# Four batch loops written out, the batch state kept in its store, and semaphores cleared ahead of the output transfers

### What is the reference?

```python
h = _L0_tok_ref(x, ...)                          # strided convolution over time
h = h + _L0_attn_ref(_layernorm(h), ...)         # selective scan
h = h + _L0_ffn_ref(_layernorm(h), ...)          # heads with experts, causal softmax
h = h + _L1_attn_ref(_layernorm(h), ...)         # low-rank attention and an MLP
h = h + _L1_ffn_ref(_layernorm(h), ...)          # causal attention, 8 experts, 2 chosen
h = h + _L2_attn_ref(_layernorm(h), ...)         # softmax attention
h = h + _L2_ffn_ref(_layernorm(h), ...)          # tree of 255 nodes
h = h + _L3_attn_ref(_layernorm(h), ...)         # scan forward and backward
h = h + _L3_ffn_ref(_layernorm(h), ...)          # 8 experts, 2 chosen
return h
```

### What was edited?

The four loops become Python loops, so every engine's program holds each iteration's instructions in sequence. Channels (the counters of a producer and a consumer) are now per batch. `h` is gone: `of_batch(h_all)` takes its place, and `of_batch(sx_all)` that of one use of `fx`, so the copies between them go. A `drain` follows the wait for `go`. The fill at the end of an iteration is shorter, that at the start of the third and fourth part longer. In the fourth part SyncE clears and releases first and then issues the batch's output transfers, and `h_done` is gone.

```diff
-            if name not in channels:
-                channels[name] = Channel(S(name + "_full"), S(name + "_free"), slots)
-            return channels[name]
+            key = batch[0], name
+            if key not in channels:
+                channels[key] = Channel(S(name + "_full"), S(name + "_free"), slots)
+            return channels[key]
+
+        def batches():
+
+            for batch[0] in range(NIT):
+                yield batch[0]
+
+        def of_batch(z):
+            return z[:, batch[0] * T:(batch[0] + 1) * T, :]
...
-            dve_norm(dve, h[:, :, :], Xs, T, D, 1e-5, "sx").then_inc(S("sx_normed"), 1)
-            dve.tensor_copy(h_all[:, bass.ds(it * T, T), :], h[:, :, :])
+            dve_norm(dve, of_batch(h_all), Xs, T, D, 1e-5, "sx").then_inc(S("sx_normed"), 1)
...
-                dve.tensor_tensor(fx[:, tiles(b), :], tok(ps, D), bt(P("f0_hlb_bc"), TB), ALU.add).then_inc(Y.free, 1)
-            dve.drain()
-            dve.tensor_copy(sx_all[:, bass.ds(it * T, T), :], fx[:, :, :])
+                dve.tensor_tensor(of_batch(sx_all)[:, tiles(b), :], tok(ps, D), bt(P("f0_hlb_bc"), TB), ALU.add).then_inc(Y.free, 1)
             dve.drain()
...
-            pe_turn(pe, A, fx, D, "f0_sx")
+            pe_turn(pe, A, of_batch(sx_all), D, None)
...
-            dve.tensor_copy(fx[:, :, :], sx_all[:, bass.ds(it * T, T), :])
-            dve.drain().then_inc(S("f0_sx"), 1)
-
-            dve.tensor_scalar(pad0[:, :, :], fx[:, :, :], 0.0, None, ALU.not_equal)
+            dve.tensor_scalar(pad0[:, :, :], of_batch(sx_all), 0.0, None, ALU.not_equal)
...
-            pe_fill(pe, 1.2, 0)
+            pe_fill(pe, 3.0, 0)
             pe_turn(pe, A, xn, D, "f1_normed")
...
-            pe_fill(pe, 2.9, 0)
+            pe_fill(pe, 5.0, 0)
             pe_turn(pe, A, xn, D, "a3_normed")
...
             e.wait_ge(go, at)
+            e.drain()
...
-            with pe.Fori(0, NIT) as it:
+            for it in batches():
                 conv_pe(pe, it)
...
-                part_over(pe, it + 1, (4.0,))
+                part_over(pe, it + 1, (0.8,))
...
-                part_over(pe, it + (NIT + 1), (5.0,))
+                part_over(pe, it + (NIT + 1), (0.8,))
...
-                part_over(pe, it + (2 * NIT + 1), (15.5, 1))
+                part_over(pe, it + (2 * NIT + 1), (5.5, 1))
...
-                part_over(pe, it + (3 * NIT + 1), (5.5, 0))
+                part_over(pe, it + (3 * NIT + 1), (0.8, 0))
...
-            with dve.Fori(0, NIT) as it:
-                dve.tensor_copy(h[:, :, :], h_all[:, bass.ds(it * T, T), :])
-                dve.drain()
+            for it in batches():
                 scan3_dve(dve)
                 ffn3_dve(dve)
-                dve.tensor_copy(h_all[:, bass.ds(it * T, T), :], h[:, :, :])
-                dve.drain().then_inc(S("h_done"), 1)
                 part_over(dve, it + (3 * NIT + 1))
...
-            with sp.Fori(0, NIT) as it:
-                sp.wait_ge(S("h_done"), 1)
-                dst = out[bass.ds(it, 1), :, :]
+            for it in batches():
+                iteration_end(4)
+                dst = out[it:it + 1, :, :]
...
-                iteration_end(4)
             sp.wait_ge(out_done, 2 * 16 * NIT)
```

More of the change, by code:

```diff
@@ L20 @@
+import itertools
 from contextlib import ExitStack
@@ L163, in audio_tower @@
         HALVES = (slice(0, 512), slice(512, LB))
-        channels = {}
+        channels, batch = {}, [0]
         def chan(name, slots):
-            if name not in channels:
-                channels[name] = Channel(S(name + "_full"), S(name + "_free"), slots)
-            return channels[name]
+            key = batch[0], name
[7 more added lines that the diff above has]
+            return z[:, batch[0] * T:(batch[0] + 1) * T, :]
         identb = sb("identb", [128, 128], BF16)
@@ L184, in audio_tower @@
         xtail = sb("xtail", [TAIL, 2 * D])
-        h = sb("h", [P0, T, D])
         X = sb("X", [P0, T, D + 1])
@@ L238, in audio_tower @@
         tbl = sb("tbl", [P0, 64])
-        preloads = iter(range(1, 64))
+        preloads = itertools.cycle(range(1, 64))
         rl = sb("rl", [P0, T, 4])
@@ L452, in conv_sp @@
         def conv_sp(sp, b):
-            src = x[bass.ds(b, 1), :, :] if not isinstance(b, int) else x[b:b + 1, :, :]
+            src = x[b:b + 1, :, :]
             for half in (slice(0, D), slice(D, 2 * D)):
@@ L503, in conv_dve @@
             dve.wait_ge(Y.full, w)
-            dve.tensor_tensor(h[:, :, :], tok(ps, D), bt(P("tok_b"), TB), ALU.add).then_inc(Y.free, 1)
+            dve.tensor_tensor(of_batch(h_all), tok(ps, D), bt(P("tok_b"), TB), ALU.add).then_inc(Y.free, 1)
             dve.drain()
@@ L592, in scan0_dve @@
         def scan0_dve(dve):
-            dve_norm(dve, h[:, :, :], xn[:, :, :], T, D, 1e-5, "a0").then_inc(S("a0_normed"), 1)
+            dve_norm(dve, of_batch(h_all), xn[:, :, :], T, D, 1e-5, "a0").then_inc(S("a0_normed"), 1)
             dve.wait_ge(S("a0_u"), 1)
@@ L639, in dve_residual @@
                 dve.wait_ge(Y2.full, w)
-                dve.tensor_tensor(h[:, tiles(b), :], h[:, tiles(b), :], tok(ps, D), ALU.add).then_inc(Y2.free, 1)
+                dve.tensor_tensor(of_batch(h_all)[:, tiles(b), :], of_batch(h_all)[:, tiles(b), :], tok(ps, D), ALU.add).then_inc(Y2.free, 1)
             dve.drain()
@@ L1050, in ffn0_dve @@
             dve.drain()
-            dve.tensor_tensor(h[:, :, :], h[:, :, :], xn[:, :, :], ALU.add)
+            dve.tensor_tensor(of_batch(h_all), of_batch(h_all), xn[:, :, :], ALU.add)
             dve.drain()
@@ L1177, in attn1_dve @@
         def attn1_dve(dve):
-            dve_norm_twice(dve, h[:, :, :], Xs, xn[:, :, :], T, 1e-5, 1e-5, "a1_n").then_inc(S("a1_normed"), 1)
+            dve_norm_twice(dve, of_batch(h_all), Xs, xn[:, :, :], T, 1e-5, 1e-5, "a1_n").then_inc(S("a1_normed"), 1)
             V = chan("a1_xm_tok", None)
@@ L1239, in attn1_dve @@
             dve_norm(dve, fx[:, :, :], xn[:, :, :], T, D, 1e-5, "a1_m").then_inc(S("a1_n2"), 1)
-            dve.tensor_tensor(h[:, :, :], h[:, :, :], fx[:, :, :], ALU.add)
+            dve.tensor_tensor(of_batch(h_all), of_batch(h_all), fx[:, :, :], ALU.add)
             dve.drain()
-            dve.tensor_tensor(h[:, :, :], h[:, :, :], bt(P("a1_W2b"), T), ALU.add)
+            dve.tensor_tensor(of_batch(h_all), of_batch(h_all), bt(P("a1_W2b"), T), ALU.add)
             dve.drain()
@@ L1388, in experts_dve @@
                     ts = slice(c * CT, (c + 1) * CT)
-                    dve.tensor_tensor(h[:, ts, :], h[:, ts, :], ps[0:P0, 0:CT * D].rearrange("p (t n) -> p t n", n=D),
+                    dve.tensor_tensor(of_batch(h_all)[:, ts, :], of_batch(h_all)[:, ts, :], ps[0:P0, 0:CT * D].rearrange("p (t n) -> p t n", n=D),
                                       ALU.add).then_inc(CY.free, 1)
@@ L1476, in ffn1_dve @@
         def ffn1_dve(dve):
-            dve_norm_twice(dve, h[:, :, :], Xs, xn[:, :, :], T, 1e-5, 1e-6, "f1_n").then_inc(S("f1_normed"), 1)
+            dve_norm_twice(dve, of_batch(h_all), Xs, xn[:, :, :], T, 1e-5, 1e-6, "f1_n").then_inc(S("f1_normed"), 1)
             R = chan("f1_rot", None)
@@ L1518, in ffn1_dve @@
             dve.tensor_copy(twice(x2tok), xn[:, :, :].unsqueeze(2).broadcast_to([P0, T, 2, D])).then_inc(S("f1_n2"), 1)
-            dve.tensor_tensor(h[:, :, :], h[:, :, :], Xs, ALU.add)
+            dve.tensor_tensor(of_batch(h_all), of_batch(h_all), Xs, ALU.add)
             Y = chan("f1_rt", None)
@@ L1639, in attn2_dve @@
         def attn2_dve(dve):
-            dve_norm(dve, h[:, :, :], Xs, T, D, 1e-5, "a2")
+            dve_norm(dve, of_batch(h_all), Xs, T, D, 1e-5, "a2")
             dve.drain().then_inc(S("a2_normed"), 1)
@@ L1730, in ffn2_dve @@
         def ffn2_dve(dve):
-            dve_norm(dve, h[:, :, :], Xs, T, D, 1e-5, "f2").then_inc(S("f2_normed"), 1)
+            dve_norm(dve, of_batch(h_all), Xs, T, D, 1e-5, "f2").then_inc(S("f2_normed"), 1)
             dve.memset(Ag[:, :, 0:1], 1.0)
@@ L1907, in scan3_dve @@
         def scan3_dve(dve):
-            dve_norm_twice(dve, h[:, :, :], Xs, xn[:, :, :], T, 1e-5, 1e-5, "a3_n").then_inc(S("a3_normed"), 1)
+            dve_norm_twice(dve, of_batch(h_all), Xs, xn[:, :, :], T, 1e-5, 1e-5, "a3_n").then_inc(S("a3_normed"), 1)
             dve.memset(xsp[:, :, 0:3], 0.0)
@@ L1956, in scan3_dve @@
                 dve.drain().then_inc(S("a3_y"), 1)
-            dve.tensor_tensor(h[:, :, :], h[:, :, :], Xs, ALU.add)
+            dve.tensor_tensor(of_batch(h_all), of_batch(h_all), Xs, ALU.add)
             dve.drain()
-            dve.tensor_tensor(h[:, :, :], h[:, :, :], bt(P("a3_fusb"), T), ALU.add)
+            dve.tensor_tensor(of_batch(h_all), of_batch(h_all), bt(P("a3_fusb"), T), ALU.add)
             dve.drain()
@@ L1988, in ffn3_dve @@
         def ffn3_dve(dve):
-            dve_norm_twice(dve, h[:, :, :], Xs, xn[:, :, :], T, 1e-5, 1e-5, "f3_n")
+            dve_norm_twice(dve, of_batch(h_all), Xs, xn[:, :, :], T, 1e-5, 1e-5, "f3_n")
```

(27 more changed lines are left out.)

### Where does the old version spend its time?

How to read it: one execution, slowest core, us unless ns; L and a number is a source line. 1 busy time by engine, 2 the same in 40 slices (tenths; PEclk the granted TensorE clock), 3 DMA queues, 4 the chain that set the end, 5 groups by cost and what they waited for, 6 DMA issues and landing times.

```text
span 3531.2 us, 60787 instructions
## 1 busy us (share of the span) xinstructions
PE 3074.5 (87%) x25424; PEld 2107.9 (60%) x25424; DVE 1971.1 (56%) x3380; ACT 1164.5 (33%) x1832; POOL 591.7 (17%) x327
## 2 busy tenths in 40 slices
PE   7888668889879889889989998998999888888888
PEld 4555345656656656676467556646756565665756
DVE  5666882482372473454356355435634867767486
ACT  3333215225225224332022113202211535445353
POOL 3222710000000000000500230050013423314042
PEclk9999769869779769889989999898999999999999
DMA  3000010000000000000000000000000000000000
GB/s 128 5 4 0 0 47 3 2 2 1 2 2 1 2 1 2 1 1 1 0 2 1 1 1 1 1 0 2 1 1 1 1 4 1 1 4 1 4 1 3
DMA packets 11110, 21.16 MB, mean 6 GB/s; under 512 B 9449, under 2 KB 9689, under 8 KB 9945
## 3 DMA queue, kind: packets, MB, share of 16 engines
q1 hardware_dynamic: 10840, 17.29, 1.3%
HBM read 16.17 MB, written 0.76 MB: 5 GB/s over the span
## 4 chain that ended last, share of the span: by engine, by line
PE 47%; DVE 27%; DVEq 10%; ACT 5%; issue 5%; PEldq 2%; ACTq 1%; DMA 1%; PEld 1%; POOLq 0%; POOL 0%; SPq 0%
PE psum L353 12%; DVE mx L853 6%; PE psum L1715 5%; PE psum L1716 5%; DVEq L1945 4%; PE psum L373 4%; DVE SCB L1946 4%; PE psum L795 3%; PE psum L810 3%; PE psum L392 3%; DVEq L610 2%; DVE SCB L611 2%; ACT FB L380 2%; PE psum L1348 2%; PE psum L364 1%
## 5 line engine op out<-in xcount | busy, mean ns | idle before, releaser
L353 PE MATMUL psum<-identb 128*128 128x128 bf16 x13684 | 888.9, 232 | 39.8 <-DVE mx L853 14.3
L353 PEld LDWEIGHTS psum<-identb 128*128 128x128 bf16 x13684 | 863.8, 105 | 83.2 <-issue 49.3
L1778 POOL TENSOR_TENSOR FB<-FB 124x2048 f32<-124x2048 f32 (+4 forms) x60 | 111.6, 1861 | 2013.9 <-DVEq L1764 2007.1
L1905 POOL TENSOR_TENSOR SCB<-SCB,FB 128x744 f32<-128x744 f32 x128 | 226.0, 1766 | 550.4 <-DVE SCB L1946 534.5
L339 ACT ACT_TABLE_LOAD x120 | 154.0, 1283 | 412.1 <-SPq L2187 407.3
L853 DVE TENSOR_REDUCE mx<-psum 124x2 f32<-124x248 f32 (+2 forms) x360 | 243.9, 751 | 15.1 <-PE psum L765 14.9
L840 ACT ACTIVATE SCB<-psum 124x744 f32<-124x744 f32 x360 | 212.5, 652 | 91.0 <-PE psum L798 77.1
L762 PE MATMUL psum<-FB 96*124 96x124 bf16 (+2 forms) x720 | 195.4, 374 | 39.9 <-DVE mx L853 28.9
L1946 DVE TENSOR_TENSOR_SCAN SCB<-SCB,psum 128x743 f32<-128x743 f32 x128 | 217.8, 1701 | 9.4
L373 PE MATMUL psum<-FB,weights 64*128 64x372 f32 (+5 forms) x432 | 181.1, 564 | 38.2 <-ACTq L382 19.9
L1831 PE MATMUL psum<-SCB,weights 128*128 128x372 f32 x512 | 192.9, 500 | 15.1 <-POOL SCB L1905 15.1
(11 more groups left out here) (376 smaller groups left out, 4816.4 us busy)
## 6 DMA issues: line engine op xcount, KB each, us to landing
weights<-pack_dram SPq DMA_DIRECT2D x3, 1497.0 KB, 17.9
tree_w<-selectors_dram SPq DMA_DIRECT2D x1, 2048.0 KB, 10.7
tree_w<-w2s_dram SPq DMA_DIRECT2D x1, 2048.0 KB
tree_w<-w2s_dram SPq DMA_DIRECT2D x1, 2032.0 KB
tree_w<-ups_dram SPq DMA_DIRECT2D x1, 1920.0 KB, 11.0
vtok<-x_dram SPq DMA_DIRECT2D x8, 186.0 KB
tree_w<-selectors_dram SPq DMA_DIRECT2D x1, 960.0 KB, 6.2
weights<-pack_dram SPq DMA_DIRECT2D x1, 790.0 KB, 4.3
```

The lines of the kernel that those rows point to most:

```text
L353: pe.matmul(PS[:, bank, 384:512], identb[:, :], identb[:, :], start=True, stop=True)
L1905: pool.tensor_tensor(RC[k % 2], RS[k % 2], CS[k % 2], ALU.mult).then_inc(S(f"a3{dn}_read"), 1)
```

### What were the times without the change?

| what | value |
|---|---|
| median of 3 | 3541.51 us (3538.12 to 3544.79) |
| profiled execution, its own time | 3533.28 us |
| profiled execution, span | 3531.2 us |
| TensorE matmul / weight load busy | 3074.5 us (87%) / 2107.9 us (60%) |
| VectorE busy | 1971.1 us (56%) |
| ScalarE / GpSimd busy | 1164.5 us (33%) / 591.7 us (17%) |
| of TensorE's matmul time, `pe_fill` (L353) | 888.9 us |
| mean granted TensorE clock | 0.899 of full speed |
| instruction transfers (q8, q14) | 3.33 MB, 0.55 MB |

### What was expected?

It took engines standing still between iterations to lie on the path: 28, 19, 30 and 12 us go, 89 in sum, less 4 us that return, giving 3456 us, between 3425 and 3492.

### Faster or slower?

Faster: a run takes 2.6% less time than it did.

| | before | changed |
|---|---|---|
| median, measured side by side | 3539.82 us (3532.33 to 3544.79) | 3446.76 us (3444.41 to 3450.03) |
| profiled execution, its own time | 3533.28 us | 3444.41 us |
| profiled execution, span | 3531.2 us | 3442.3 us |
| mean granted TensorE clock | 0.899 | 0.900 |

The ratio is 0.9739 (0.972 to 0.9759): 93 us less. A later repeat on another occasion, beside its own runs of the kernel before, gave 3452.63 against 3516.54 us, a ratio of 0.9818 (0.9785 to 0.9852), 64 us less. The two intervals do not overlap. The changed kernel moved by 6 us between the two occasions, the kernel before by 23 us, so how much the change is worth depends on the occasion: 64 to 93 us.

A forecast was written before the change was run, and what follows sets the result against it.

The forecast's parts named there:

- 89 us of waits: All passages between iterations and loops: waits of every engine, lying on the path, that go; 89 us in sum.
- 4 us return: Whole kernel: 4 us left for delays that return, giving 3456 us.
- straight passages: Three passages from one loop into the next: they lose copies and fill, 4 us each, 12 us.
- 28 us for three repeats of the second loop: Second loop's boundaries: no copy and no 5 us fill before the transposes, about 9 us a repeat less.
- 19 us for the fourth: Fourth loop's boundaries: 12.3 us fall to some 6.1 (release 0.7, norm 3.3, remaining fill about 2), 6.2 a repeat.
- two idle stretches: Second loop's boundary: VectorE's 3.43 us and TensorE's 3.56 us behind its fill, both put on the jump back.
- VectorE's 3.43 us: Second loop's boundary: VectorE's copy said to begin 3.43 us after its release with nothing to wait for.
- The 30 us estimated together: First and third loops: 5 us a repeat, set below the second and fourth loops' figures.
- The strongest way to a slower kernel: First two loops: less fill lowers granted clock by a tenth, costing about 150 us, near 3605 us; slower overall 0.05.
- the reason given: Granted clock: a fall held unlikely because idle stretches shrink together with the fill.
- the 5.72 us by which VectorE started late: Fourth loop's boundary: VectorE idle 5.72 us, including SyncE's two output transfers ahead of the clearing; straight passage shows 0.74.

The follow-up runs named there:

- the first four experiments: Before with loops written out, 3498.04 us; before with the six new fills, 3512.41; changed kernel with old fills, 3479.14; changed kernel with transfers ahead of clearing, 3444.38.

### Why was the prediction right, and where its steps missed?

**Main cause.** The kernel went from 3539.82 to 3446.76 us because the stretch in which TensorE stands between two batches got shorter: from its last useful matmul to its next transposes, over 15 passages, it is 98.4 us instead of 183.4, which is 85.0 of the 88.9 us by which the profiled spans differ. Most of it comes from two parts. With the loops written out alone those gaps fell by 36 us (time 3498.04 against 3524.36 us), with the six fills of the change alone by 21 us (3512.41 us), with both by 67 us (3471.05 against 3516.54 us). So 57 of the 67 us are what the two parts bring one by one, and 10 come only from both together. Removing the copies of the state is worth 11 us of the gaps once the fill is short (116.7 to 105.6 us), and clearing ahead of the output transfers another 7 to 11, by the two profiles of the changed kernel.

**The total.** The prediction had 89 us of waits go and 4 us return, and gave 3456 us in 3425 to 3492; measured were 3446.76 us. The gaps, 85.0 us less, confirm the mechanism at almost its size. That the time came so close is in part luck. In one place alone 12.8 us returned instead of 4 in all (below, at the straight passages), and other work between the gaps was 16.7 us shorter in the same two profiles, for which no part of the change is shown as the cause. A repeat beside other runs of before showed 64 us instead of 93, mostly because the kernel before ran at 3516.54 us there, five of its seven runs at a granted clock of 0.901 to 0.908. What moved it was not isolated: the work between the gaps varies with the granted clock, and one iteration of the third loop of the changed kernel took 282.7 us at 0.96 or 290.8 at 0.92 in one profile.

**Second and fourth loop.** The prediction took 28 us for three repeats of the second loop and 19 us for the fourth; by gaps it was 26.2 and 17.8 us. It read the two idle stretches, of VectorE and of TensorE behind its fill, as the jump back. The trace bears that out: a taken jump held TensorE for 3.4 to 4.6 us in loops 2 to 4, and one that fell through for 0.08 us. One reading was loose: VectorE's 3.43 us began with the end of its last copy (688.40), ahead of the release; from its jump (688.86) to its next copy it is 2.9 us. In the fourth loop what stays was 7.0 us at the first repeat instead of 6.1, since the norm took 3.7 us instead of 3.3 and the transposes then waited 2.8 us for the fill instead of about 2.

**First and third loop.** The 30 us estimated together were 26.1 by gaps. But the jump, without which the gap in the second loop was 3.5 us shorter a repeat, took nothing to speak of in the first. A taken jump cost TensorE 0.2 us there; the 12.3 us came from the shorter fill, since with the loops written out alone the gap stayed at 5.9 us, and with the six fills of the change alone it fell from 5.2 to 2.0 us. The bodies differ in length, which the busy time by stretch shows for one iteration of the first loop of the kernel before:

```profile
core 0: us, PE busy (x) PEld busy (x) DVE busy (x) ACT busy (x) POOL busy (x), PEclk, DMA share, GB/s
...
112.00:206.00 94.00, 83.27 (x677) 52.32 (x675) 62.96 (x90) 35.88 (x52) 28.16 (x16) 0.97 0.02 4
1776.00:2084.00 308.00, 285.36 (x2171) 191.59 (x2169) 148.83 (x306) 62.16 (x106) 48.14 (x30) 0.92 0.00 1
```

The first row has 677 matmuls and 675 weight loads on TensorE; the second, of the third loop, 2,171 and 2,169. The Trainium skill, page "Runtime: NRT & Kernel Launch", section "Instruction fetch mechanics", says that a taken branch whose target is outside the window of instructions held at the engine waits for the target's page to be fetched by DMA. The trace agrees in that the jump over the short body took 0.2 us and those over the long ones 3.4 to 4.6 us; no run here changed the length of a body alone, so the fetch as the reason is not shown.

**The straight passages.** This is the step that missed: for the three passages from one loop into the next the prediction took 4 us each, 12 us that stay away. Their gaps lost 11.9, 1.1 and 2.0 us, and the first of these came back at once. Behind the passage into the second part GpSimd splits the expert weights for 56 to 57 us. Before, the first operations of VectorE to meet that work were copies: the one of `sx_all` took 7.45 us instead of the 0.36 us that it takes in later iterations. Now the copies are gone, and casts and multiplications meet more of it. VectorE before, then in the changed kernel:

```profile
399.66 7.45 DVE L960 COPY fx<-sx_all 124x384 f32 x1
...
421.09 8.45 DVE L735 CAST SCB<-SCB 128x744 bf16<-128x744 f32 x1
```

```profile
399.91 10.17 DVE L741 CAST SCB<-SCB 128x744 bf16<-128x744 f32 x1
...
445.08 0.55 DVE L741 CAST SCB<-SCB 128x744 bf16<-128x744 f32 x1
```

The cast took 8.45 us beside GpSimd before, 10.17 us now, and 0.55 us later. Summed over all of VectorE's operations during the split, the excess over what the same operations took later is an estimated 42 us before and 41 us in the changed kernel: what VectorE loses there stayed the same, and only the operations that lose it changed. The first iteration of the second loop, between its gaps, was 293.0 us instead of 280.2, 12.8 us longer; it was 288 to 301 us in every kernel with the loops written out and 280 to 283 us in the two with loops. Starting earlier only moved the wait. In the other two passages the transposes still come 2.7 us behind the norm, held by the fill at the start of the part, which the change made longer.

**The clock.** The strongest way to a slower kernel was said to be a granted clock lower by a tenth with less fill. In the changed kernel it did not happen (0.899 to 0.900 over the whole, 0.84 before and after over the first two parts), which agrees with the reason given, that the idle stretches shrink with the fill; no run tests that reason by itself. In one place it happened on a small scale: at the first repeat of the third loop TensorE idled for 3.7 us, and the fill behind it took 90 ns a matmul instead of 64. With the six fills of the change and the jumps kept, it did happen in the third loop: TensorE idle for 7.59 us, a granted clock of 0.53 over the second half of that stretch and the fill behind it, and a gap of 20.0 us instead of 19.6. That kernel gained 12 us, with a granted clock of 0.884 to 0.894 over its runs against 0.889 to 0.906 before. Its gap in the fourth loop grew as well, from 12.8 to 14.2 us, but there because the fill at the start had 85 matmuls instead of 49, at 90 ns each where it had been 92.

**Copies and order.** They were not given terms of their own. Together they took nothing from the gaps while the fill was long (147.6 us with both as before, 148.4 with both changed). The time was even so 19 us lower with both changed (3479.14 against 3498.04 us), outside the gaps and at a higher granted clock; the cause of that stays open. Behind a short fill the copies were worth 11 us. The order was inside the 5.72 us by which VectorE started late; putting it back in the changed kernel made VectorE wait 2.47 instead of 0.52 us and the gaps 7.2 us longer.

### What carries over to other kernels?

When every engine meets at the end of an iteration, add up what lies in series between the last useful matmul and the next: fill, release, jump, copies. Take them away together, because each one can cover the next: here fewer copies took nothing from the gaps behind a long fill, and the shorter fill took 21 us from them with the jumps left in, 31 with the loops written out, and 50 with the copies gone as well. A fill that seems too long may be holding the clock through a stall that follows, as in the third loop here, so look at what stands behind it before cutting it.

### What did the runs show of the hardware?

- A taken jump on TensorE cost 0.2 us in a loop of 677 matmuls an iteration and 3.4 to 4.6 us in loops of 1,451 to 2,171. In the second loop VectorE's next copy came 2.9 us after its jump. Writing the loops out alone did not add to the instruction traffic: queues q8 and q14 moved 3.87 MB, and 3.88 MB before.
- In the third loop an idle stretch of 2.93 us left TensorE's granted clock at 1.00 and one of 7.59 us went with 0.53. In the fourth loop of the kernel before, idle stretches of 2.7 to 3.2 us were followed by a fill at 92 ns a matmul instead of 64, so the length of the stretch alone does not decide.
- A cast of 128x744 on VectorE took 10.17 us while GpSimd worked on 128x3840 tiles, and 0.55 us afterwards.
- The same code ran one iteration of the third loop in 282.7 or 290.8 us, at a granted clock of 0.96 or 0.92. The runs of the kernel before spread from 3504 to 3552 us beside the first four experiments, so parts worth 10 us were read from the gaps and not from the times.
